# Attention in a fused two-layer block: the four score maxima of a step issued one by one, and the value products split into two pairs of heads with a maximum between them

## The diff under test

The two blocks of two maxima in a step become four single ones. The order on TensorE in a step was: scores, scores, max, max, jobs, values of four heads, max, max, jobs. It becomes: scores, scores, max, jobs, max, values of heads 0 and 1, max, values of heads 2 and 3, max, jobs. (Two steps of each layer, the fourth and the fifth, have six maxima; the two more come in the last place.) VectorE takes the reductions in the same new order. The last six steps of a layer have no maxima, and there the two value blocks follow each other directly. No product or reduction is added or dropped.

```diff
         def maxima_at(i, place):
-            n = 3 if i in (TPB - 1, TPB) else 2
+            halves = 3 if i in (TPB - 1, TPB) else 2
             first = 2 * (i + TPB + 1) + (0 if i < TPB else 1 if i == TPB else 2)
-            return [divmod(h, 2) for h in (range(first, first + 1) if place == 0 else range(first + 1, first + n))]
+            ones = [(h // 2, 2 * (h % 2) + k) for h in range(first, first + halves) for k in range(2)]
+            return ones[place:place + 1] if place < 3 else ones[3:]
...
-                def maxima(m, half, slots=("m0", "m1")):
+                def maximum(m, j, slots=("m0", "m1")):
...
-                    if qt == 0 and half == 0:
+                    if qt == 0 and j == 0:
                         wait_taken(pe, (L, "stack", G, 1))
-                    if qt == 0 and half == 1 and G < 3:
+                    if qt == 0 and j == 2 and G < 3:
                         wait_taken(pe, (L, "stack", G, 0))
-                    if qt == 0 and G >= 3:
-                        pe.wait_ge(Kp_set, HPG * (L * KEYS + G - 3) + 2 * (half + 1))
+                    if qt == 0 and j % 2 == 0 and G >= 3:
+                        pe.wait_ge(Kp_set, HPG * (L * KEYS + G - 3) + j + 2)
+                    p = claim((L, "max", G, qt, j), slots[j % 2])
+                    filled(mm(p, Qs[:, G % 3, qt * P:(qt + 1) * P], Kp[:, G % 3, j, :], start=True, stop=True),
+                           (L, "max", G, qt, j))
+
+                def maxima(m, half, *slots):
                     for j in (2 * half, 2 * half + 1):
-                        p = claim((L, "max", G, qt, j), slots[j % 2])
-                        filled(mm(p, Qs[:, G % 3, qt * P:(qt + 1) * P], Kp[:, G % 3, j, :], start=True, stop=True),
-                               (L, "max", G, qt, j))
+                        maximum(m, j, *slots)
...
-                def values(i):
+                def values(i, parts=(0, 1)):
                     G, kt = divmod(i, TPB)
                     b, g = divmod(G, NG)
-                    if kt == 0:
+                    if kt == 0 and 0 in parts:
                         claim((L, "pv", G), "pv")
                         wait_taken(pe, (L, "v", b))
                     p = ps("pv")
-                    for jp in range(2):
+                    for jp in parts:
                         wait_taken(pe, (L, "s", i, jp))
-                    for j in range(HPG):
+                    for j in range(2 * parts[0], 2 * parts[-1] + 2):
                         r = 2 * (i % 2) + j // 2
                         last = mm(p[SL * j:SL * j + VW, :], vaug[:, b, kt, g * HPG + j, :], E4[:, r, j % 2, :],
                                   start=(kt == 0), stop=(kt == TPB - 1), tile_position=(0, SL * j))
+                    if parts[-1] == 0:
+                        return
...
                         for m in maxima_at(i, 0):
-                            maxima(*m)
+                            maximum(*m)
                         for k in jobs(L, i, 0):
                             job(*k)
+                        for m in maxima_at(i, 1):
+                            maximum(*m)
                         if i:
-                            values(i - 1)
-                        for m in maxima_at(i, 1):
-                            maxima(*m)
+                            values(i - 1, (0,))
+                        for m in maxima_at(i, 2):
+                            maximum(*m)
+                        if i:
+                            values(i - 1, (1,))
+                        for m in maxima_at(i, 3):
+                            maximum(*m)
                         for k in jobs(L, i, 1):
                             job(*k)
...
                         for m in maxima_at(i, 0):
-                            maxima(*m)
+                            maximum(*m)
                         for k in jobs(L, i, 0):
                             job(*k)
-                        for m in maxima_at(i, 1):
-                            maxima(*m)
+                        for part in (1, 2, 3):
+                            for m in maxima_at(i, part):
+                                maximum(*m)
```

More of the change, by code:

```diff
@@ L1349, in vsum_, with maximum @@
                     link(V.reciprocal(coh2[:, b, :, :], coh[:, :, :]))
-                def maxima(m, half):
+                def maximum(m, j):
                     G, qt = divmod(m, TPB)
@@ L1354, in maxima @@
                         return
+                    key = (L, "max", G, qt, j)
+                    p = wait_full(dve, key)
+                    V.reduce_max(mx[:, G % 2, qt, j:j + 1], p, AX.X).then_inc(taken[filled_at[key][0]], 1)
+                def maxima(m, half):
                     for j in (2 * half, 2 * half + 1):
-                        key = (L, "max", G, qt, j)
-                        p = wait_full(dve, key)
-                        V.reduce_max(mx[:, G % 2, qt, j:j + 1], p, AX.X).then_inc(taken[filled_at[key][0]], 1)
+                        maximum(m, j)
                 def place(G):
```

## The program it belongs to

```python
# x: (2, 512, 128), 16 heads; layer 0: head width 4, layer 1: head width 8
scores = jnp.einsum('bhsk,bhtk->bhst', Q[..., :KPH], K) / math.sqrt(KPH)
attn = jax.nn.softmax(scores, axis=-1)
ao = jnp.einsum('bhst,bhtv->bhsv', attn, V)                       # layer 0
...
attn = jax.nn.softmax(jnp.einsum('bhid,bhjd->bhij', q, k) / jnp.sqrt(jnp.float32(HD)), axis=-1)
mod = attn * coh[..., None]
mod = mod / (mod.sum(-1, keepdims=True) + 1e-08)
mod = (1.0 - fi) * mod + fi * fa[:, None, :, None]
out = jnp.einsum('bhij,bhjd->bhid', mod, v)                       # layer 1
```

## Baseline

| | value |
|---|---|
| median of 3 runs | 532.77 us (530.98 to 543.91) |
| profiled execution, its own time | 532.81 us |
| profiled execution, span | 530.7 us |
| TensorE matmul busy | 467.3 us (88%) |
| VectorE busy | 314.5 us (59%) |
| ScalarE busy | 276.8 us (52%) |
| GpSimd busy | 115.8 us (22%) |
| the 256 reductions of maxima, VectorE | 164.6 us, 685 ns each |
| the 128 exponentials, ScalarE | 123.7 us, 1022 ns each |
| the 256 products for the maxima | 105.7 us, 472 ns each |
| the value products, 512 records | 67.5 us, 599 ns each |

### Its profile

One profiled execution on the slowest core, in us unless ns is written; L12 is line 12 of the kernel. 1 busy time (PEld: TensorE's weight loads), 2 busy tenths in 40 slices (PEclk: granted clock), 3 DMA queues, 4 the chain that ended last, 5 costly groups with the idle time before them and its releaser, 6 DMA issues.

```text
span 530.7 us, 8264 instructions
## 1 busy us (share of the span) xinstructions
PE 467.3 (88%) x2895; PEld 309.1 (58%) x2895; DVE 314.5 (59%) x863; ACT 276.8 (52%) x496; POOL 115.8 (22%) x141
## 2 busy tenths in 40 slices
PE   6859999889879999999999988989999988889970
PEld 6748889764334333436997873334434333769970
DVE  4543876467868888753453667877887761402223
ACT  4453455564446666685636544556565663115540
POOL 6460006005254111100100000101111005322551
PEclk9888999999989999999999987999999999899995
DMA  8935102009930000200000000000000004440003
GB/s 309 391 116 159 31 26 66 26 16 160 412 127 2 0 1 2 72 9 1 1 0 1 2 0 1 1 0 2 1 0 1 0 2 163 187 109 5 18 17 123
DMA packets 22567, 33.99 MB, mean 64 GB/s; under 512 B 2349, under 2 KB 18344, under 8 KB 21760
## 3 DMA queue, kind: packets, MB, share of 16 engines
q1 hardware_dynamic: 20192, 28.46, 16.1%
q0 software_dynamic: 2336, 5.02, 3.0%
HBM read 24.91 MB, written 9.85 MB: 65 GB/s over the span
## 4 chain that ended last, share of the span: by engine, by line
issue 65%; PE 21%; DVE 3%; ACT 3%; SPq 2%; DMA 2%; another core or an unknown queue 1%; DVEq 0%; POOLq 0%; POOL 0%; ACTq 0%
PE PS L684 5%; PE PS L825 3%; PE PS L816 3%; PE PS L675 3%; PE PS L692 2%; PE PS L408 2%; SPq L1589 1%; PE PS L653 1%; ACT Kp L942 1%; DVE x_tok L1538 1%; DMA early<-early_dram 1%; DMA wb<-packed_rows 1%; DMA xT_yT<-result_pairs 1%; DVE c L1217 1%
## 5 line engine op out<-in xcount | busy, mean ns | idle before, releaser
L1358 DVE TENSOR_REDUCE mx<-PS 128x1 f32<-128x512 f32 x256 | 164.6, 685 | 49.3 <-PE PS L512 48.3
L958 ACT ACTIVATE wc_late<-PS 128x1024 f32<-128x1024 f32 x128 | 123.7, 1022 | 56.7 <-PE PS L530 56.7
L512 PE MATMUL PS<-Kp,Qs 128*128 128x512 f32 x256 | 105.7, 472 | 13.8 <-DVE mx L1358 7.1
L512 PEld LDWEIGHTS PS<-Kp,Qs 128*128 128x128 f32 x256 | 43.3, 191 | 90.2 <-DVE mx L1358 49.4
L545 PE MATMUL PS<-wc_late,v_c 128*16 128x512 f32 x512 | 67.5, 599 | 1.2 <-issue 1.2
L1655 POOL CAST Kp<-Ks 32x512 fp32r<-32x512 f32 x40 | 24.4, 609 | 121.2 <-ACT Ks L937 119.3
L530 PE MATMUL PS<-Qm,Kp 32*128 32x512 f32 x256 | 35.4, 509 | 2.5 <-ACT wc_late L958 1.4
L1267 DVE SCALAR_TENSOR_TENSOR x_tok<-PS,cw,x_tok 128x128 f32<-128x128 f32 x64 | 18.0, 344 | 32.6 <-PE PS L785 32.6
L1073 ACT ACTIVATE work<-PS,late 128x160 f32<-128x160 f32 x64 | 19.9, 397 | 32.0 <-PE PS L816 30.8
L785 PEld LDWEIGHTS PS<-wb,work 128*128 128x128 f32 x256 | 32.6, 200 | 1.7 <-issue 0.5
L785 PE MATMUL PS<-wb,work 128*128 128x128 f32 x256 | 32.8, 284 | 0.0
(11 more groups left out here) (280 smaller groups left out, 733.7 us busy)
## 6 DMA issues: line engine op xcount, KB each, us to landing
wa<-wa_dram SPq DMA_DIRECT2D x8, 514.0 KB, 9.0
wa<-wc_dram SPq DMA_DIRECT2D x2, 2048.0 KB, 18.1
wc_late<-wc_dram SPq DMA_DIRECT2D x2, 2048.0 KB, 10.7
sel<-sel_dram POOLq DMA_DIRECT2D x2, 1024.0 KB, 5.8
wb<-wb_dram SPq DMA_DIRECT2D x1, 2048.0 KB, 17.3
y_pairs<-work SPq DMA_DIRECT2D x28, 64.0 KB
late<-late_dram SPq DMA_DIRECT2D x1, 1508.0 KB
packed_rows<-ao SPq DMA_DIRECT2D x1, 1290.0 KB
```

Of the source, the lines that this page charges most:

```text
L512: filled(mm(p, Qs[:, G % 3, qt * P:(qt + 1) * P], Kp[:, G % 3, j, :], start=True, stop=True), (L, "max", G, qt, j))
L958: A(E4[:, 2 * (i % 2) + jp, :, :], p, ACT.Exp, scale=float(HD[L]) ** -0.5).then_inc(taken[f"s{jp}"], 1)
L1358: V.reduce_max(mx[:, G % 2, qt, j:j + 1], p, AX.X).then_inc(taken[filled_at[key][0]], 1)
```

## Measured

Run time went up by 9.0%.

The changed kernel takes 580.27 us (median of 10 runs, 575.65 to 584.92), the kernel before 537.05 us in 10 runs. The ratio is 1.0903, with a 95% interval of 1.0854 to 1.0952: slower by 9%. This ratio compares fast runs with fast runs: five of the ten runs of the kernel before lie between 540.82 and 545.57 us, and it is taken against the other five, from 530.62 to 533.27 us, where the medians of all runs would give 8%. The profiled execution took 576.74 us with a span of 574.8 us, 44.1 us more than before.

The account below looks back on a forecast made before the run. TensorE was taken to bound the attention steps, VectorE a close second. 49 us of second streaming less 10 to 20 us of waits, about 34 us, on 532.8 us gave 567 us, 8 times in 10 between 552 and 583 us.

Parts of the forecast that it names:

- TensorE sets the pace of these steps, and VectorE is a close second: Attention steps: a plain step takes 2.81 us on TensorE, and VectorE's four reductions need 2.58 us of it.
- the wait of 0.85 us ahead of the maximum behind the values, which the profile puts down to VectorE, is the values' streaming: Before the maximum after the values: the reduction freed its slot at about 193.8, so TensorE's idle 0.85 us is values streaming.
- the split costs 0.98 us in each of 50 steps, 49 us: Steps with a maximum between value pairs: two heads stream as long as four, about 0.98 us paid twice, 49 us more.
- 10 to 20 us of waits for slots come back: TensorE's waits for free slots in attention steps: 0.2 to 0.4 us a step estimated as real, 10 to 20 us returned.
- maxima spread over the step: Attention steps: with single maxima spread out, TensorE waits less for a free slot, returning 10 to 20 us in all.
- The sum: Whole kernel: 49 us of added streaming less the returned waits, 29 to 39 us, about 34 us, on 532.8 us.

## Looking back

### Why the prediction was right on the cause and short on the size

Here a pair is the value products of two heads, 16 output columns each, and a plain step is one with scores, maxima and values and no job. Fifty steps, steps 1 to 25 of each layer counted from 0, have a maximum between the pairs.

**The main cause.** A full-array product between two pairs of heads ends the overlap of their column blocks. The four value products of a step stream side by side in 0.98 us; each pair alone takes 0.97 us as well. With the maximum between them every one of the 50 steps pays that twice. With the third maximum moved behind the second pair, and nothing else, the kernel took 536.2 us against 537.6 us of the kernel before; with the pairs split and the first two maxima together again, steps 1 to 25 of both layers took 247.15 us, as in the changed kernel (247.06), against 202.32 before. Here the Trainium skill, TensorEngine Tiling (Array Packing), section Key Properties, fits: different tiles can work in parallel, and a change of the tiling mode drains the engine. The traces agree: the full-array maximum's weight load comes 0.85 us after the last weight load of a value block. The scores, which use 32 rows of the array, also start 0.97 us after a pair where they follow it directly; whether they would split the pairs as a full-array product does was not run.

**Forecast: TensorE sets the pace of these steps, and VectorE is a close second.** Right. In the kernel before, reductions shortened from 0.69 to 0.42 us took 14.32 us out of the 202.32 us, so VectorE did hold TensorE up there. In the changed kernel VectorE only waited longer for the maxima's products (82.1 us instead of 48.3), and the loss appeared on TensorE in full, 44.74 us in steps 1 to 25 beside 44.1 us of span.

**Forecast: the wait of 0.85 us ahead of the maximum behind the values, which the profile puts down to VectorE, is the values' streaming.** Right. With the shorter reductions in the kernel before, that wait was still 0.85 us, though both reductions were done 0.36 us before it ended. The changed kernel's steps 1 to 25 fell by only 1.87 us with them, though the list of waits had put 49.3 us down to the reductions. With value products of half the columns the next maximum came 0.43 us sooner.

**Forecast: the split costs 0.98 us in each of 50 steps, 49 us.** This is the step that failed: the term was mis-sized. With short reductions on both sides, which leave next to no wait for VectorE, the split cost 57.19 us, 1.14 us a step. The forecast counted the second streaming and left out that the split also leaves lone full-array products between value or score products. Two maxima behind each other take 0.65 to 0.67 us up to the next block: their two weight loads are done within 0.34 us, while the first one still streams. Behind a lone one the next block's weights load only after 0.43 us. In the changed kernel the pair of maxima behind the values became two lone ones, 0.86 instead of about 0.65 us. With two maxima put together between the pairs, the plain step fell from 3.90 to 3.71 us. For the plain step 0.97 + 0.2 us are the 1.16 us by which it grew over its 2.74 us without waits. In steps with jobs nothing of the kind was saved by that order: steps 8 to 25 as a whole fell by 1.47 us, from 165.87 to 164.40, as much as their eight plain steps save.

**Forecast: 10 to 20 us of waits for slots come back.** Right in size, in part by luck. The kernel before with short reductions was 14.32 us shorter in steps 1 to 25, the changed one 1.87 us; so the split gave 12.45 us back. But the reason given, maxima spread over the step, did little of it: with single maxima and the value products whole, steps 8 to 25 became 1.68 us shorter (132.69 against 134.37 us), and all of steps 1 to 25 no shorter. The likely reason, not shown by a run of its own, is that TensorE's plain step of 3.90 us became so long that the reductions, 2.58 us of it, finish under it.

**The sum.** 57.19 - 12.45 = 44.74 us, where the forecast had 49 - 15 = 34 us. Of the missing 10.7 us, 8.2 us are the price of the split and 2.5 us the waits. The forecast time of 567 us stood against 580.27 us measured; the sum of the steps on top of 532.8 us gives 577.5 us, near the profiled execution (576.74 us), and the rest lies within the spread of the kernel's ten runs (575.65 to 584.92 us).

### What to carry to other kernels

Keep products that share the array by column blocks in one uninterrupted run: what costs is the number of runs, not the number of heads in one, and a full-array product between two of them charges the whole stream of the narrow ones (0.97 us here) a second time. Count a changeover for each full-array product that stands alone between narrow ones as well (0.43 us here, against 0.33 us for each of two together). Before an order is changed to spare a wait, shorten the work that is waited for and see what the wait is really worth: here 49 us in the list of waits were 14 us in one kernel and 2 us in the other, by reductions 0.27 us shorter. Compare traces over stretches with the same granted clock: here steps 1 to 7 of both layers took 67.95 and 70.72 us in two kernels whose times agree within 1%.

### What the runs showed of the hardware that was not expected

- A value block that comes from two calls with separate waits still overlaps in full: eight records in 1.05 us, as long as nothing of full width stands between them.
- A value block's price splits into 0.86 us that scales with its 512 columns and 0.11 us that does not (0.97 us with 512 columns, 0.54 us with 256, taken as a straight line). It was 0.97 us both up to a full-array product and up to scores of 32 rows.
- A lone full-array product of 512 columns between value or score products takes 0.43 us from start to the next start, two in a row 0.66 us.
